# Decoder layer on one core: a new job order in the loop, maxima over partitions by transposes, and cross weights released in four steps

**Trace summary.** How to read it: one execution, slowest core, us unless ns; L and a number is a source line. 1 busy time by engine, 2 the same in 40 slices (tenths; PEclk the granted TensorE clock), 3 DMA queues, 4 the chain that set the end, 5 groups by cost and what they waited for, 6 DMA issues and landing times.

```text
span 1803.1 us, 52021 instructions
## 1 busy us (share of the span) xinstructions
PE 1601.0 (89%) x16033; PEld 1421.2 (79%) x16052; DVE 1517.7 (84%) x6181; ACT 1059.2 (59%) x2205; POOL 1055.4 (59%) x1172
## 2 busy tenths in 40 slices
PE   5599999999999999999999999999999999768898
PEld 4488888888888888888888888888888888654465
DVE  3698888888898888888888888888888888539876
ACT  3455565565565555555555565556655565449875
POOL 2376666676666666666666666666676666631000
PEclk9799999999999999999999999999999999879999
DMA  6000000000000000000000000000000000212055
GB/s 196 1 19 23 21 26 26 26 26 26 26 26 26 25 26 26 26 19 20 23 26 26 26 26 26 25 18 26 26 26 26 26 26 21 83 53 77 31 169 175
DMA packets 77732, 71.01 MB, mean 39 GB/s; under 512 B 6272, under 2 KB 77184, under 8 KB 77696
## 3 DMA queue, kind: packets, MB, share of 16 engines
q1 hardware_dynamic: 76736, 70.41, 12.1%
q10 hardware_dynamic: 960, 0.13, 0.1%
HBM read 45.36 MB, written 25.17 MB: 39 GB/s over the span
## 4 chain that ended last, share of the span: by engine, by line
PE 43%; DVE 20%; issue 16%; ACT 9%; POOL 5%; DMA 5%; SPq 1%; DVEq 0%; ACTq 0%; POOLq 0%
PE banks L107 11%; PE banks L109 10%; PE banks L108 10%; DMA x_in<-in_x_dram 4%; DVE xn L1089 3%; PE banks L770 2%; DVE sparse_in L1201 2%; PE banks L660 2%; DVE stats L1079 2%; PE banks L794 2%; DVE scores L1122 2%; PE banks L1664 1%; PE banks L755 1%; ACT sparse_in L915 1%; DVE tile_max L1769 1%
## 5 line engine op out<-in xcount | busy, mean ns | idle before, releaser
L555 POOL TENSOR_TENSOR exp_t<-exp_copy,exp_t 128x512 f16<-128x512 f32 x256 | 299.2, 1174 | 198.1 <-ACT exp_copy L954 197.2
L549 POOL TENSOR_TENSOR shifted<-scores,score_max 128x512 f32<-128x512 f32 x256 | 267.4, 1049 | 49.6 <-DVE score_max L1122 35.4
L1122 DVE CUSTOM_DVE_ANT_0 scores<-banks,mask 128x128 f32<-128x128 f32 x1024 | 231.8, 285 | 12.3 <-POOL shifted L549 2.6
L541 POOL TENSOR_TENSOR v_nat<-kv_copy,v_nat 128x512 f16<-128x512 f32 x128 | 145.2, 1134 | 95.6 <-ACT kv_copy L942 95.5
L952 ACT ACTIVATE exp_t<-banks 128x512 f16<-128x512 f32 x256 | 152.8, 597 | 73.4 <-PE banks L770 69.8
L939 ACT ACTIVATE q_t<-banks 128x512 f16<-128x512 f32 x128 | 72.9, 596 | 194.4 <-PE banks L109 193.7
L107 PE MATMUL banks<-ctx_t,cross_Wk 128*128 128x256 f32 x512 | 154.0, 301 | 5.9 <-POOL cross_Wo L260 5.8
L942 ACT ACTIVATE kv_copy<-banks 128x512 f32<-128x512 f32 x256 | 155.3, 607 | 4.8 <-POOL k_t L541 4.8
L770 PE MATMUL banks<-ident,shifted 128*128 128x128 f32 x1024 | 155.7, 281 | 0.2 <-POOL shifted L549 0.2
L541 POOL TENSOR_TENSOR k_t<-kv_copy,k_t 128x512 f16<-128x512 f32 x128 | 148.5, 1169 | 10.8 <-issue 6.7
L954 ACT ACTIVATE exp_copy<-banks 128x512 f32<-128x512 f32 x256 | 154.5, 604 | 0.0
(11 more groups left out here) (242 smaller groups left out, 5693.8 us busy)
## 6 DMA issues: line engine op xcount, KB each, us to landing
x_in<-in_x_dram SPq DMA_DIRECT2D x32, 256.0 KB, 2.8
ctx_in<-in_ctx_dram SPq DMA_DIRECT2D x32, 256.0 KB, 2.7
x_residual<-x SPq DMA_DIRECT2D x64, 128.0 KB, 1.7
x_normalised<-normed SPq DMA_DIRECT2D x32, 256.0 KB, 2.2
shared<-x_normalised SPq DMA_DIRECT2D x8, 1024.0 KB, 5.2
shared<-x_residual SPq DMA_DIRECT2D x16, 512.0 KB, 3.8
out_dram<-shared SPq DMA_DIRECT2D x16, 512.0 KB, 2.9
mask<-in_fside_Bx1xSxS_dram SPq DMA_DIRECT2D x64, 64.0 KB, 1.9
```

The source lines that it names most:

```text
L541: pool.tensor_tensor(hilo(dst, *at)[LO], src, hilo(dst, *at)[HI], ALU.subtract).then_inc(kv_split, 1)
L549: pool.tensor_tensor(shifted[:, q % 2], scores[:, q % 2], score_max[:, q % 2, :].unsqueeze(2).to_broadcast([P, QUAD, P]), ALU.subtract).th ...
L555: pool.tensor_tensor(exp_t[:, q % 2, LO], exp_copy[:, q % 2], exp_t[:, q % 2, HI], ALU.subtract).then_inc(exp_split, 1)
L1122: op = dve.tensor_tensor_reduce(scores[:, q % 2, h, :], sc_bank(q)[:, tile(h)], mask[:, b, :], 1.0, NEG, ALU.add, ALU.max, score_max[:, q ...
```

**Timings so far.**

- median of 3 executions: 1793.79 us (1792.17 to 1795.85)
- profiled execution: 1805.32 us, span 1803.1 us
- TensorE matmul busy: 1601.0 us (89%)
- VectorE busy: 1517.7 us (84%)
- ScalarE busy: 1059.2 us (59%)
- GpSimd busy: 1055.4 us (59%)

**Computes.**

```python
x = x + attn(layernorm(x))          # one head, width 256
x = x + xattn(layernorm(x), ctx, ctx, mask)   # 16 heads of 64, no biases
x = x + ffn(layernorm(x))           # 256 -> 1024 -> 256

# attn: raw = Q K^T / 16
out = (softmax(causal raw) @ V + softmax(Q Kc^T / 16) @ Vc + softmax(top-64 of raw, others 0) @ V) / 3.0
return out @ Wo + bo                # Kc, Vc: means over groups of 4 rows
# ffn
def _quant_per_tensor(x):
    scale = jnp.maximum(jnp.max(jnp.abs(x)), 1e-6) / 127.0
    return round(x / scale), scale
def _qlinear(x, w, b):              # w1 then exact gelu, then w2
    return (matmul(xq, wq.T) + b) * (sw * sx)
```

**Modification.** The lists of all engines and of the DMA queue are put in a new order. These are the lists of one full iteration; + marks a job of pair i+1, ' one of pair i-1, and the others are of pair i.

```diff
-(J_K0, J_K1, J_PT0, J_PT1, J_K2, J_X, J_AO, J_V0, J_G, J_V1, J_RAW, J_X1, J_K3, J_Q0,
- J_Q1, J_Q2, J_VV0, J_Q3, J_VV2, J_VV1, J_VV3, J_CTX) = range(22)
+(J_PT1, J_K0, J_K1, J_PT0, J_AO, J_X, J_K2, J_V0, J_V1, J_G, J_K3, J_X1, J_RAW, J_Q1,
+ J_Q0, J_Q2, J_Q3, J_VV0, J_VV1, J_VV2, J_VV3, J_CTX) = range(22)
...
-OF_NEXT_PAIR = (J_X, J_V0, J_G, J_V1, J_RAW, J_CTX)
+OF_NEXT_PAIR = (J_X, J_V0, J_V1, J_G, J_RAW, J_CTX)
...
-BACK = ["pv0", "pv1", "pv2", "ct0", "pv3", "pv4", "ct1", "pv5", "out0", "pv6", "pv7", "ct2", "ct3", "out1"]
...
+BACK = ["pv0", "pv1", "ct0", "pv2", "pv3", "pv4", "ct1", "pv5", "out0", "pv6", "pv7", "ct2", "ct3", "out1"]
...
...
-    N_T, N_A, N_VO, N_COL, N_ROW, N_CROSS = 0, 3, 4, 5, 6, 7
...
-    bank_of = lambda n: psum[:, PREP_BANK + n % 4, :]
+    N_T, N_A, N_VO, N_COL, N_ROW, CROSS = 0, 3, 4, 5, 6, 100
...
+    bank_of = lambda n: psum[:, PREP_BANK + TURNS.index(n) % 4, :]
+
+    def begin(pe, n):
+        turn = TURNS.index(n)
+        if turn >= 4:
+
+            m = TURNS[turn - 4]
+            pe.wait_ge(cross_copied if m >= CROSS else fold_done, m - CROSS + 1 if m >= CROSS else m + 1)
+        return bank_of(n)
...
-    def wait_cross(pe):
-        pe.wait_ge(cross_split, len(cross_jobs))
+    def wait_cross(pe, n):
+
+        pe.wait_ge(cross_split, 4 * ("Wk", "Wv", "Wq", "Wo").index(n) + 4)
...
+    def cross_lo(pool, k0, k1):
+        for k in range(k0, k1):
             pool.wait_ge(cross_copied, k + 1)
-            pool.tensor_tensor(cross_part(k, LO), cross_copy[:, k % 2, :], cross_part(k, HI).bitcast(F32),
+            pool.tensor_tensor(cross_part(k, LO), cross_copy[:, k % COPIES, :], cross_part(k, HI).bitcast(F32),
                                ALU.subtract).then_inc(cross_split, 1)
...
             if ahead:
                 load_x(i + 1)
             if front:
+                load_mask(1, i)
                 load_mask(0, i)
-                load_mask(1, i)
+            if ahead:
+                load_context(i + 1)
             if back:
                 store_x2(0, i - 1)
-            if ahead:
-                load_context(i + 1)
-            if back:
                 store_x2(1, i - 1)
                 store_normed(i - 1)
...
                 exp_lo(0, i)
-                lo(J_VV2, i)
                 shift(2, i)
-                lo(J_VV1, i)
-                shift(3, i)
             if back and not front:
                 ffn_of["split_b2"](pool)
             if back:
                 x2_deviation(i - 1)
             if front:
+                shift(3, i)
+                lo(J_VV2, i)
...
-            def evacuated(k, n):
-                pe.wait_ge(fj_free[k % 2], evacuations(n, k))
+            def evacuated(n, job, *jobs):
+
+                other = [k for k in jobs if k % 2 != job % 2]
+                if other:
+                    pe.wait_ge(fj_free[max(other) % 2], evacuations(n, max(other)))
...
             def keys(m, n):
-                evacuated(J_CTX, n)
+                if first(n):
+                    weights_of["wait_cross"](pe, "Wk")
+                evacuated(n, J_K[m], J_CTX)
                 project(J_K[m], (2 * m, 2 * m + 1), keep["cross_Wk"], ctx_t)
...
-            if back:
-                output(0, i - 1)
-            if back and not front:
                 ffn_weights(2)
                 ffn_weights(3)
...
                 ffn_weights(7)
             if front:
                 values(2, i)
-                scores(1, i)
-                values(1, i)
-            if back:
-                output(1, i - 1)
+                values(3, i)
+                scores(2, i)
+            if ahead:
+                context_transpose(i + 1)
             if front:
                 exp_transpose(1, i)
-                values(3, i)
-            if ahead:
-                context_transpose(i + 1)
-            if front:
-                scores(2, i)
                 exp_transpose(2, i)
...
+            if ahead and front:
+                self_softmax(i + 1)
+            if front:
+                hi(J_VV2, i)
+                hi(J_VV3, i)
+            if back and not front:
+                ffn_of["prime"](act)
+            if back:
+                normalise_x2(i - 1)
             if back and not front:
                 ffn_of["weight_take"](act, 0)
...
-                hi(J_VV1, i)
+            if ahead:
+                hi(J_CTX, i + 1)
+            if front:
                 exponential(1, i)
-            if ahead:
-                hi(J_CTX, i + 1)
-            if front:
-                hi(J_VV3, i)
-            if back and not front:
-                ffn_of["prime"](act)
-            if back:
-                normalise_x2(i - 1)
...
         weights_of["cross_hi"](act, 0, 4)
         body(-1, False, False, True)
-        weights_of["cross_hi"](act, 4, 16)
+        weights_of["cross_hi"](act, 8, 16)
...
-            if front:
-                add_mask(2, i)
+            if front:
                 add_mask(3, i)
             if ahead:
                 mix(i + 1)
-            if back:
-                second_residual(1, i - 1)
-                x2_statistics(i - 1)
             if ahead and front:
                 lo(J_CTX, i + 1)
+            if back:
+                largest_of_x2(i - 1)
             if front:
                 add_mask(4, i)
-            if back:
-                largest_of_x2(i - 1)
...
+        weights_of["few"](dve)
+        statistics(0, x_in, stats, stats_x, moments, moments_x)
         weights_of["transposed"](dve)
-        statistics(0, x_in, stats, stats_x, moments, moments_x)
+        normalise(0, x_in, moments, rstd, rstd_x, xn, xn_ready)
         weights_of["fold_lo"](dve)
-        normalise(0, x_in, moments, rstd, rstd_x, xn, xn_ready)
...
-    def weight_all(pool):
-        for k in range(2):
-            pool.wait_ge(abs_ready, k + 1)
-            pool.partition_all_reduce(keep["wmax"][:, k:k + 1], keep["wabs"][:, k:k + 1], P, RMAX).then_inc(abs_all, 1)
+
+    W_BANK = 2
+
+    def weight_row(pe):
+        pe.wait_ge(abs_ready, 2)
+        pe.transpose(psum[0:2, W_BANK, 0:P], keep["wabs"][:], keep["ident"][:]).then_inc(abs_row, 1)
+
+    def weight_one(dve):
+        dve.wait_ge(abs_row, 1)
+        dve.tensor_reduce(keep["wmax"][0:2, 0:1], psum[0:2, W_BANK, 0:P], AX, ALU.max).then_inc(abs_one, 1)
+
+    def weight_spread(pe):
+        pe.wait_ge(abs_one, 1)
+        pe.transpose(psum[:, W_BANK, P:P + 2], keep["wmax"][0:2, 0:1].to_broadcast([2, P]),
+                     keep["ident"][0:2, 0:2]).then_inc(abs_all, 1)
+
+    def peak_spread(pe, k):
+        bank = PEAK_BANK[k]
+        pe.wait_ge(peak_own, k + 1)
+        pe.transpose(psum[0:1, bank, 0:P], peak[:, 2 * k:2 * k + 1], keep["ident"][:]).then_inc(peak_row, 1)
+        pe.wait_ge(peak_one, k + 1)
+        pe.transpose(psum[:, bank, P:P + 1], peak[0:1, 2 * k + 1:2 * k + 2].to_broadcast([1, P]),
+                     keep["ident"][0:1, 0:1]).then_inc(peak_all, 1)
     def quantise(dve, k):
         w = (w1_nat, w2_nat)[k]
-        dve.wait_ge(abs_all, k + 1)
-        dve.tensor_scalar(keep["w_scale"][:, k:k + 1], keep["wmax"][:, k:k + 1], MIN_RANGE, 1.0 / QP,
+        dve.wait_ge(abs_all, 1)
+        dve.tensor_scalar(keep["w_scale"][:, k:k + 1], psum[:, W_BANK, P + k:P + k + 1], MIN_RANGE, 1.0 / QP,
...
-        def largest(k):
-            pool.wait_ge(peak_own, k + 1)
-            pool.partition_all_reduce(peak[:, 2 * k + 1:2 * k + 2], peak[:, 2 * k:2 * k + 1], P,
-                                      RMAX).then_inc(peak_all, 1)
...
-        largest(0)
         pool.wait_ge(scales_done, 1)
...
-        largest(1)
...
     def tensor(pe):
+        peak_spread(pe, 0)
         pe.wait_ge(w_taken, W_JOBS)
...
                 hidden_unit(u2_bank(n), SEQUENCE[k], t, u2_full)
+                if n == U2 - 1:
+                    peak_spread(pe, 1)
...
             dve.tensor_reduce(peak[:, 2 * k:2 * k + 1], maxima, AX, ALU.max).then_inc(peak_own, 1)
+            dve.wait_ge(peak_row, k + 1)
+            dve.tensor_reduce(peak[0:1, 2 * k + 1:2 * k + 2], psum[0:1, PEAK_BANK[k], 0:P], AX, ALU.max).then_inc(peak_one, 1)
             dve.wait_ge(peak_all, k + 1)
-            dve.tensor_scalar(scale[:, k:k + 1], peak[:, 2 * k + 1:2 * k + 2], MIN_RANGE, 1.0 / QP,
+            dve.tensor_scalar(scale[:, k:k + 1], psum[:, PEAK_BANK[k], P:P + 1], MIN_RANGE, 1.0 / QP,
                               ALU.max, ALU.mult).then_inc(scale_step, 1)
```

More of the change, by code:

```diff
@@ L218, in fold, with cross_transposes @@
         mm.then_inc(fold_full, 1)
-    def cross_transposes(pe, begin, end):
+    def cross_transposes(pe, k0, k1):
         ident = keep["ident"]
-        for k in range(begin, end):
+        for k in range(k0, k1):
             n, kt, g = cross_jobs[k]
@@ L835, in body @@
                 fold_value(1, i + 1)
+            if ahead and not front:
+                weights_of["cross_transposes"](pe, 4, 8)
+            if ahead:
+                fold_query(i + 1)
+            if front:
+                keys(3, i)
```

(49 more changed lines are left out.)

310 lines of the change are left out of this document (149 added, 161 removed).

**Predicted.** The prediction took the loop as bound by TensorE, busy 92% of an iteration, and by a recurrence that makes it wait. Sum: 1793.8 - 40 (loop) - 8 (start), end zero = 1746 us, range 1710 to 1784.

**Outcome.** The kernel now needs 6.4% less time.

| | before | after |
|---|---|---|
| median | 1794.82 us (4 executions) | 1681.66 us (4 executions) |
| ratio | | 0.9359 (0.9339 to 0.9378) |
| profiled execution, span | 1803.1 us | 1678.4 us |

A forecast was written before the change was run, and what follows sets the result against it.

The forecast's parts named there:

- The chain makes TensorE wait, and the residual ahead of the mix frees it: In the loop, second residual to normalised x takes 12.4 us; TensorE idles 2.4 us at x's transposes; the new order starts it earlier.
- Over half of TensorE's wait of 2.4 us goes, 1.3 us an iteration, 40 us: In the loop, TensorE's wait for the normalised x shrinks by 1.3 us in each of 31 iterations, 40 us in all.
- VectorE as the next bound: In the loop, VectorE, busy 89%, becomes the next bound once TensorE's wait shrinks.
- Part is given back, as the transposes of x stand ahead of a key job: On TensorE in the loop, moving x's transpose ahead of a key job gives back part of the chain's earlier start; no separate size.
- The start, 8 us: TensorE's 5.8 us wait for Wo's last split and GpSimd's 5.8 us before the weight maxima leave the first keys' path: 8 us.
- The end, zero: At the end, the maxima save some 4 us and weight jobs moved behind the last pair cost about as much: zero.
- The other side: a new wait for the mix, 1803 us: TensorE waits 2.8 us for the later mix in place of 2.4, plus 5 us at the end: about 1803 us; slower, chance 0.08.

**Why the prediction was wrong.**

The direction was right and the size was not: 1746 us was forecast, with 1710 as the lower end, and 1681.66 us were measured.

The main cause of the outcome is the chain from the second residual of the last pair over its normalisation, the store on the DMA queue, and the load, statistics and normalisation of the next x. It held the loop at 47.15 us, and it now starts earlier against the iteration. (It is not shorter: from that residual to the transposes of the next x it took 13.2 us before and 13.0 us after, in the mean.) Moving the residual and its statistics ahead of the softmax mix in the old kernel, and nothing else, took the period to 44.58 us; with the store also moved behind the next load, which the new order does not do, it was 43.76 us and the kernel took 1705.61 us, a ratio of 0.941, where the whole new order has 0.936 and 43.25 us. Putting the residual, ScalarE's normalisation and VectorE's maximum of that pair back to their late places in the new kernel gave back 2.99 of its 3.90 us.

Point by point:

- **The chain makes TensorE wait, and the residual ahead of the mix frees it.** Right: alone, in the old kernel, that exchange takes 2.57 us off an iteration.
- **Over half of TensorE's wait of 2.4 us goes, 1.3 us an iteration, 40 us.** This is the step that failed: 3.90 us went in each iteration, about 113 us. The term was sized as a part of one row of TensorE's waits, that for the normalised x, and three things were left out of it: the other waits, the clock, and lengths that changed with the place.
- **The other waits of TensorE.** All its waits made 3.73 us of idle time in an iteration, of which the normalised x had 2.2; 0.70 us are left. Moving the residual alone in the old kernel took away the wait of 0.9 us for ScalarE's copy, too. Which part of the order took away the wait of 0.5 us for the fold of the values was not tested.
- **The clock.** Behind 17 of 20 waits of 2.4 us TensorE was granted two thirds of its clock over 5 us (part of it at 1.2 GHz), and behind none of 7 waits of 1.4 to 1.5 us. Such an iteration took 47.8 us, one with the same wait and the full clock 46.9: 0.6 us for each iteration of the loop, on top of the wait. With transposes repeated inside the wait the clock was 1.00, and the old kernel was 17.8 us faster with more work to do. The page TensorE: Matmul & The Clock Gate of the Trainium skill says, under HAM oscillation, that a wait between stretches of work can throttle TensorE again each time, so that the next stretch starts cold; by that, a wait costs more than its own length, and the runs agree. The waits of that page's case are about 3 to 5 us; here waits of 2.4 us had this effect in 17 of 20 cases.
- **Durations taken as fixed.** The four products of the mix took 0.77 us each in the mean beside GpSimd's wide tensor operations (0.35 us where VectorE's started first, 1.2 us where GpSimd's was already running) and 0.35 us at their new place; in the old kernel with the store behind the load, the normalisation of x fell from 1.10 to 0.41 us in the mean. The prediction moved jobs about with their old lengths. It also named VectorE as the next bound: its busy time fell from 41.8 to 40.0 us an iteration instead, 92% of the new period, and TensorE, busy 98% of it, is the bound. The page SBUF — State Buffer of the Trainium skill says, under Who interferes with whom, that a VectorE operation with two inputs in SBUF, or a tensor_scalar in a two-port mode, contends with GpSimd for a shared port pair, and that issue order decides which of the two is blocked. The lengths of the products, which have two inputs, agree with it. Those of the normalisation, a tensor_scalar, follow the start order in the same way, but no run shows in which mode it ran.
- **Part is given back, as the transposes of x stand ahead of a key job.** Not seen: these transposes do not wait in the changed kernel. They start 0.05 us after the normalised x is complete, so there is no slack left there either.
- **The start, 8 us.** 11.5 us were measured. The prediction put it to both the wait for the last weight and the issue time at the reductions. With the reductions alone left out in the old kernel it started 7.7 us earlier. In the new kernel the last weight is split at 50.0 us, while TensorE waits 12.2 us, until 55.85, for the first probabilities: the release in steps is not what ends last there. The other 3.8 us of the start were not isolated. The page GPSIMD Engine Reference of the Trainium skill gives, under Instruction dispatch, about 6 us for the load of code at the first call of a loaded kernel, with no instruction in the profile; the 5.8 us of issue time ahead of the reductions agree with it, and 6.7 us follow behind them.
- **The end, zero.** Right: the last iterations and the network took 284.6 us before and 284.4 after. The prediction had a saving and a cost of about 4 us cancel there; neither was tested alone, so this may be luck.
- **The other side: a new wait for the mix, 1803 us.** It did not come: TensorE's one listed wait in the new loop is 0.6 us, for the low part of the context. With the chain put back to its late place in the new kernel small waits at the probabilities do show, 1.0 us an iteration, but the mix stands early there; they come behind VectorE's wait of 1.7 us for the normalised pair.

Seen beside this: TensorE's wait for the normalised x in the old kernel was 1.4 us in 7 iterations and 2.4 us in 20, as the load of x landed within 2.71 us or not before 2.74 us. In the first case VectorE's first normalisation of x started ahead of GpSimd's operation and took 0.41 us, in the other it took 1.23 us or more.

Left open: which lists carry the 0.5 us an iteration that the two placements do not give; where 1.2 us of added TensorE busy time come from with the chain put back late in the new kernel; and why 3 of the 20 long waits brought no drop.

**What to carry to other kernels.**

In a loop whose two busiest engines stand at 89 and 92%, size a gain from the whole idle time of the bounding engine in an iteration and from its clock behind each wait: freeing a chain that showed 2.2 us of wait was worth 3.4 us here. Before moving an operation of VectorE, look at what GpSimd runs beside it at both places. And where a chain runs round the loop, ask for its first late job and put that in front of work that nobody waits for; one exchange on VectorE gave two thirds of this change.

**What the runs showed of the hardware that I had not expected.**

- VectorE's float32 operations between SBUF tiles took about three times as long when one of GpSimd's 128x512 tensor operations was already running or started within 0.1 us: 1.2 us in place of 0.35 (two inputs, 128x128), 1.1 to 1.4 in place of 0.41 us (one input, 128x256). Started ahead of it, or beside operations of 128x2, they kept their short length.
- The first of two such operations took 0.41 us when it started by 5.05 us behind the load of x and 1.23 us or more from 5.09 us on, in all 27 iterations of the old kernel's loop, where GpSimd's operation started at 5.2 us.
- TensorE's clock fell to its lower level behind 17 of 20 idle stretches of 2.4 us in a loop otherwise busy, and behind none of 7 of 1.4 to 1.5 us; 1.4 us of added work inside the stretch made the kernel 17.8 us faster.
- Two reductions over the partitions with 0.7 us of busy time between them held GpSimd for 13.2 us, from 55.5 to 68.7 us; with two copies in their place the same stretch was 4.2 us.
